# Entering the second attention layer: chunk-wise first query stack, moved value tiles, ramp work in half pieces

### What is the reference?

```python
x = _L0_xattn_ref(ctx_2048, x, mask, ...)          # (4, 512, 512)
q = x @ Wq + bq                                    # 32 heads of 16
k = ctx @ Wk + bk                                  # 8 heads of 16, 1601 rows
v = ctx @ Wv + bv
scores = jnp.einsum('bkgld,bksd->bkgls', q, k) * scale + mask
attn = softmax(scores); out = einsum(attn, v) @ Wo + bo
x = out + x; x = (x - mean) * rsqrt(var + eps) * gamma + beta
```

### Which lines change?

Value tiles 4 and 5 go before and behind the transposes of x1, tile 8 goes to the ramp, and tiles 6 and 7 stay behind the query matmuls. The first stack is copied in two parts, one for each query chunk, each as soon as its chunk is split; ScalarE issues its share in between its own evictions. The ramp has 18 pieces (a quarter of a query chunk or half a value tile), one after each second A from the second such A on. The value bias of the ramp tiles is added by GpSimd, where it was a matmul. GpSimd computes the low part of the masks before it waits for the placing matrix. ScalarE carries out one exponential ahead of the ramp.

```diff
@@ -89,7 +89,7 @@
 NOSB0 = 8
 NLAST0 = 8
 NW = 6
-EARLY_V, RAMP_V = 4, 4
+EARLY_V, RAMP_V = 4, 5
 RAMP_Q = (2, 3)
 
 WK1_ROW = 1
@@ -108,7 +108,7 @@
 L1_SEMAPHORES = ["wo_in", "maskN_in", "bc_in", "stack_ones", "stack_zeros", "m_full", "a_full", "a_reduced",
                  "nmax", "max_hi", "max_hilo", "b_full", "masked", "exp", "pv", "maskP_bounded", "maskP_hi",
                  "maskP_lo", "copied", "masked_by_pool", "zeros", "sums", "max_plus_hi", "osb", "rsum", "att",
-                 "max_rows", "place_in", "place", "ramp_full", "ramp_done", "queries_split", "var", "rstd", "minus_half", "o_full", "y", "norm", "out"]
+                 "max_rows", "values_biased", "first_q_in0", "first_q_in1", "place_in", "place", "ramp_full", "ramp_done", "queries_split", "var", "rstd", "minus_half", "o_full", "y", "norm", "out"]
 L1_SEMAPHORES += [f"k_in{i}" for i in range(KSLOTS)]
 L1_SEMAPHORES += [f"q_in{i}" for i in range(SLOTS)]
 L1_SEMAPHORES += [f"maskT_in{i}" for i in range(3)] + [f"maskP_in{i}" for i in range(2)]
@@ -452,14 +452,15 @@
 
 def with_ramp(plan):
 
-    work = [("v", t) for t in range(T1 - RAMP_V, T1)]
-    for i, g in enumerate(RAMP_Q):
-        work[3 * i:3 * i] = [("q", g, 0), ("q", g, 1)]
-    out = []
+    work = [("q", g, ko) for g in RAMP_Q for ko in range(KO)] + [("v", t, half) for t in range(T1 - RAMP_V, T1) for half in range(2)]
+    out, n = [], 0
     for item in plan:
         out.append(item)
-        if item[0] == "A" and sum(x[0] == "A" for x in out) % 3 == 0 and work:
-            out.append(work.pop(0))
+        if item[0] == "A" and item[4] and work:
+            n += 1
+            if n > 1:
+                out.append(work.pop(0))
+    assert not work
     return out
 
 
@@ -1081,7 +1082,7 @@
     s_mn1, s_c1, s_low = (sem("l1_" + n) for n in ("maskN_in", "bc_in", "maskP_bounded"))
     s_mp = [sem(f"l1_maskP_in{i}") for i in range(2)]
     s_k1 = [sem(f"l1_k_in{i}") for i in range(KSLOTS)]
-    s_stack = [sem(f"l1_q_in{i}") for i in range(SLOTS)]
+    s_first = [sem(f"l1_first_q_in{j}") for j in range(2)]
     s_w = [sem(f"mid_mlp_w_in{i}") for i in range(NW)]
     s_v, s_vfree, s_s, s_sfree = (sem("mid_" + n) for n in ("v_full", "v_free", "s_full", "s_free"))
     s_pre, s_y, s_ssq, s_rs, s_yn = (sem("mid_" + n) for n in ("pre", "y", "ssq", "rs", "yn"))
@@ -1121,8 +1122,9 @@
         sp.wait_ge(s_split, 4 - EARLY_J)
         copy_keys(sp, kst, k1, 0, s_k1)
         sp.wait_ge(s_zeros, 1)
-        sp.wait_ge(s_split, kq[("Q", 1)])
-        copy_queries(sp, qst, q1, 0, s_stack, (0,))
+        for j in range(2):
+            sp.wait_ge(s_split, kq[("Q", j)])
+            copy_first_queries(sp, qst, q1, 0, j, s_first[j])
 
     @block.gpsimd
     def _(pool):
@@ -1174,6 +1176,10 @@
                 for out in (q1[:, i, 0, :], val[:, m % 2, 0:L]):
                     mm = act.activation(out, src[:, 0:L], ACT.Identity, bias=bqs[:, i:i + 1], scale=D1 ** -0.5)
                 mm.then_inc(s_sfree, 1)
+                if i == 0:
+                    act.wait_ge(s_zeros, 1)
+                act.wait_ge(s_split, m)
+                copy_first_queries(act, qst, q1, 1, i, s_first[i])
 
             elif k == "H":
                 if i >= 2:
@@ -1186,9 +1192,6 @@
                 dst = nTs[0] if k == "T" else x1T
                 act.activation(dst[:, :, i * P:(i + 1) * P], src.rearrange("p (k n) -> p k n", k=KO),
                                ACT.Copy).then_inc(s_sfree, 1)
-        act.wait_ge(s_zeros, 1)
-        act.wait_ge(s_split, kq[("Q", 1)])
-        copy_queries(act, qst, q1, 0, s_stack, (1,))
 
     @block.vector
     def _(dve):
@@ -1263,8 +1266,10 @@
         for q in range(QT):
             dve.wait_ge(s_pre, 2 + QT + q)
             dve.tensor_tensor(x1[:, q, :], acc[:, q, :], xo[:, q, :], ALU.add).then_inc(s_x1, 1)
+        for t in range(EARLY_V, EARLY_V + 2):
+            values(t)
         dve.memset(qst[:, :, :].bitcast(F32), 0.0).then_inc(s_zeros, 1)
-        for t in range(EARLY_V, T1 - RAMP_V):
+        for t in range(EARLY_V + 2, T1 - RAMP_V):
             values(t)
 
     @block.tensor
@@ -1340,12 +1345,14 @@
                 down(f - 1)
         down(NF - 1)
 
+        value(EARLY_V)
         for q in range(QT):
             dst = bank_s(("XT", q))
             pe.wait_ge(s_x1, q + 1)
             for ko in range(KO):
                 mm = pe.transpose(dst[:, ko * P:(ko + 1) * P], x1[:, q, ko * P:(ko + 1) * P], ident[:, :])
             mm.then_inc(s_s, 1)
+        value(EARLY_V + 1)
         pe.wait_ge(s_sfree, na[("XT", QT - 1)])
         pe.wait_ge(s_wq1, 16)
         for g in range(KO - len(RAMP_Q)):
@@ -1379,6 +1386,13 @@
         for half in (0, 64):
             sp.dma_start(kst[half + row:half + row + 16, kv % KSLOTS, 0:N1].bitcast(F32),
                          k1[16 * kv:16 * kv + 16, part, :].bitcast(F32)).then_inc(s_k[kv % KSLOTS], 16)
+
+
+def copy_first_queries(queue, qst, q1, e, j, s_first):
+
+    for row, part in ((0, 0), (16, 0), (48, 1)):
+        queue.dma_start(qst[64 * e + row:64 * e + row + 16, 0, j * L:(j + 1) * L].bitcast(F32),
+                        q1[16 * e:16 * e + 16, j, part, :].bitcast(F32)).then_inc(s_first, 16)
 
 
 def copy_queries(sp, qst, q1, p, s_stack, halves=(0, 1)):
@@ -1413,7 +1427,7 @@
     maskT = [own_T[:, i, :] if i < OWN_T else free[:, 1, (i - OWN_T) * L:(i - OWN_T + 1) * L] for i in range(len(OTHER_KT))]
     maskP = [own_P[:, i, :] if i < OWN_P else free[:, 0, 0:4 * L].bitcast(F32R) for i in range(len(PE_KT))]
     maskP = [x.rearrange("p (b a n) -> p b a n", b=2, a=2) for x in maskP]
-    place = sb("place", [P, 2, P], F32R)
+    place, unused = sb("place", [P, 2, P], F32R), sb("unused", [P, 1])
     placed = keep["tile_b"][:, 3, 0:2 * P].rearrange("p (a n) -> p a n", a=2)
     kst = key_stacks(keep["split_w"])
     qst = keep["qst"]
@@ -1436,6 +1450,7 @@
     s_mp = [sem(f"l1_maskP_in{i}") for i in range(2)]
     s_k = [sem(f"l1_k_in{i}") for i in range(KSLOTS)]
     s_stack = [sem(f"l1_q_in{i}") for i in range(SLOTS)]
+    s_first, s_biased = [sem(f"l1_first_q_in{j}") for j in range(2)], sem("l1_values_biased")
     s_ones = sem("l1_stack_ones")
     s_m = sem("l1_m_full")
     s_a, s_red = sem("l1_a_full"), sem("l1_a_reduced")
@@ -1464,14 +1479,13 @@
     copied, added = order(plan, "C"), order(plan, "D")
     by_pe = order([x for x in plan if x[0] == "B" and masked_by(*x[1:]) == "p"], "B")
     raw = raw_masks(keep)
-    ramp = order(plan, "v", "q")
-    ramp = {x: i + 1 for i, x in enumerate([x for x in ramp if x[0] == "v" or x[2]])}
+    ramp = {x: i + 1 for i, x in enumerate([x for x in plan if x[0] == "v" and x[2] or x[0] == "q" and x[2] == KO - 1])}
     value = keep["tile_b"][:, 3, L:2 * L]
     x1T, wq1, wv1, bv1 = attn, wo, narrow_weights(keep["tile_b"])[1], value_rows(keep)[3]
 
     def n_ramp(burst):
 
-        return max([n for x, n in ramp.items() if x[0] == "v" and x[1] in burst], default=0)
+        return sum(x[0] == "v" and x[1] <= max(burst) for x in ramp)
 
     def scores(n, r):
 
@@ -1533,21 +1547,31 @@
         pool.memset(mhalf[:, :], -0.5).then_inc(s_half, 1)
         pool.memset(mz[:, :, :, :].bitcast(F32), 0.0).then_inc(s_zero, 1)
 
+        def low_masks(i):
+            pool.wait_ge(s_mhi, i + 1)
+            pool.tensor_tensor(maskP[i][:, 1, :, :], raw[i].rearrange("p (a n) -> p a n", a=2), maskP[i][:, 0, :, :].bitcast(F32),
+                               ALU.subtract).then_inc(s_mlo, 1)
+
+        for i in range(len(PE_KT) - RAW_LATE):
+            low_masks(i)
         pool.wait_ge(s_place_in, 16)
         pool.tensor_copy(place[:, :, :], placed).then_inc(s_place, 1)
         for i in range(len(PE_KT) - RAW_LATE, len(PE_KT)):
             pool.wait_ge(s_mp[1], 16)
             pool.tensor_scalar(raw[i], raw[i], LOWEST, None, ALU.max).then_inc(s_low, 1)
-        for i in range(len(PE_KT)):
-            pool.wait_ge(s_mhi, i + 1)
-            pool.tensor_tensor(maskP[i][:, 1, :, :], raw[i].rearrange("p (a n) -> p a n", a=2), maskP[i][:, 0, :, :].bitcast(F32),
-                               ALU.subtract).then_inc(s_mlo, 1)
+            low_masks(i)
         for item in plan:
 
-            if item[0] == "q" and item[2]:
+            if item[0] == "q" and item[2] == KO - 1:
                 g = item[1]
                 pool.wait_ge(s_ramped, ramp[item])
                 pool.tensor_tensor(q1[:, g, 1, :], value, q1[:, g, 0, :].bitcast(F32), ALU.subtract).then_inc(s_q, 1)
+
+            elif item[0] == "v" and item[2]:
+                t, r = item[1], rows(item[1], N1)
+                pool.wait_ge(s_ramped, ramp[item])
+                pool.tensor_tensor(V1[0:r, t, :, 0:D1], V1[0:r, t, :, 0:D1], bv1[0:r, :].rearrange("p (k d) -> p k d", d=D1),
+                                   ALU.add).then_inc(s_biased, 1)
 
             elif item[0] == "G":
                 _, p, t = item
@@ -1566,9 +1590,10 @@
         for i in range(len(PE_KT)):
             act.wait_ge(s_low, i + 1)
```

(34 more changed lines are left out.)

### What did one profiled run look like?

One profiled execution on the slowest core, in us unless ns is written; L12 is line 12 of the kernel. 1 busy time (PEld: TensorE's weight loads), 2 busy tenths in 40 slices (PEclk: granted clock), 3 DMA queues, 4 the chain that ended last, 5 costly groups with the idle time before them and its releaser, 6 DMA issues. The chain is left out here.

```text
span 553.3 us, 9874 instructions; the slowest of 8 cores (548.0 to 553.3 us)
## 1 busy us (share of the span) xinstructions
PE 509.8 (92%) x3500; PEld 338.2 (61%) x3500; DVE 381.0 (69%) x1008; ACT 302.1 (55%) x407; POOL 275.5 (50%) x154
## 2 busy tenths in 40 slices
PE   2699999999899999999989989889999999999893
PEld 1588797887666676664679967564545455454331
DVE  0555225448777877734599845978898998998755
ACT  0422221217656656672232322079999899899970
POOL 0311111207889979993050031438869659677411
PEclk9799999999999999999999989979999999999998
DMA  8941158613635535701967734924042240400000
GB/s 203 282 157 57 59 128 194 181 47 95 137 93 133 139 72 135 207 2 58 272 224 198 238 42 60 182 90 45 17 61 30 32 55 7 46 2 0 2 1 38
DMA packets 27342, 55.64 MB, mean 101 GB/s; under 512 B 4781, under 2 KB 16878, under 8 KB 25374
## 3 DMA queue, kind: packets, MB, share of 16 engines
q1 hardware_dynamic: 20190, 47.75, 37.3%
q10 hardware_dynamic: 7104, 7.26, 4.2%
HBM read 36.11 MB, written 7.02 MB: 78 GB/s over the span
## 5 line engine op out<-in xcount | busy, mean ns | idle before, releaser
L1642 DVE CUSTOM_DVE_ANT_0 tile_b<-l_psR,maskN 128x400 f32<-128x400 f32 (+1 forms) x256 | 132.7, 570 | 19.7 <-PE l_psR L1741 18.7
L1557 POOL TENSOR_TENSOR l_pt<-l_pt,l_maskT 128x1024 f32<-128x1024 f32 x50 | 118.0, 2401 | 53.2 <-ACT l_pt L1597 53.2
L861 DVE TENSOR_REDUCE l_acc<-l_psR 128x1 f32<-128x424 f32 (+1 forms) x160 | 87.2, 590 | 22.1 <-PE l_psR L969 21.6
L706 POOL TENSOR_TENSOR l_pair_sums<-l_pt 128x1024 f32<-128x1024 f32 x31 | 73.7, 2383 | 22.7 <-ACT l_pt L798 22.1
L798 ACT ACTIVATE l_pt<-l_psB 128x1024 f32<-128x1024 f32 x64 | 65.4, 1026 | 26.9 <-PE l_psO L1008 11.8
L1741 PE MATMUL l_psR<-split_w,qst 64*128 64x400 f32 (+1 forms) x256 | 74.3, 417 | 5.5 <-DVE l_acc L1642 2.5
L1612 ACT ACTIVATE l_pt<-l_pt 128x1024 f32<-128x1024 f32 (+1 forms) x73 | 75.6, 1063 | 1.4 <-POOL l_pt L1557 0.4
L1741 PEld LDWEIGHTS l_psR<-split_w,qst 64*128 64x128 f32 x256 | 37.9, 186 | 58.8 <-DVE l_acc L1642 48.5
L697 POOL TENSOR_TENSOR l_tok<-hT,l_tok 128x1024 fp32r<-128x1024 f32 (+1 forms) x9 | 18.3, 2028 | 91.2 <-ACT l_tok L774 91.2
L1794 PE MATMUL l_psO<-l_pt,V 128*32 128x512 f32 (+1 forms) x416 | 58.7, 604 | 0.1
L969 PE MATMUL l_psR<-l_kst,l_qst 128*128 128x424 f32 (+1 forms) x160 | 52.5, 385 | 4.6 <-issue 1.7
(11 more groups left out here) (157 smaller groups left out, 805.0 us busy)
## 6 DMA issues: line engine op xcount, KB each, us to landing
l_kst<-l_later_keys SPq DMA_DIRECT2D x36, 264.1 KB, 4.5
mid_w<-in_w SPq DMA_DIRECT2D x32, 256.0 KB, 4.0
l_later_keys<-tile_c ACTq DMA_DIRECT2D x21, 256.0 KB, 3.8
split_w<-proj SPq DMA_DIRECT2D x48, 100.1 KB, 3.8
l_kst<-proj SPq DMA_DIRECT2D x12, 264.1 KB, 4.3
l_qst<-proj SPq DMA_DIRECT2D x64, 32.0 KB, 2.2
maskN<-in_maskN SPq DMA_DIRECT2D x2, 800.5 KB, 8.8
hT<-in_ctxT SPq DMA_DIRECT2D x2, 800.0 KB, 16.7
```

The source lines that it names most:

```text
L706: pool.tensor_tensor(pair_sums[:, i, :], pt[:, (full - 1) % NPT0, :], pt[:, full % NPT0, :], ALU.add).then_inc(s_pairs, 1)
L861: dve.tensor_reduce(acc[:, h % 2, qt, c:c + 1], psR[:, ring[at] % NR, 0:w], AX.X, ALU.max).then_inc(s_red, 1)
L1557: pool.tensor_tensor(probabilities(n, r), probabilities(n, r), mask_of(t, r), ALU.add).then_inc(s_padd, 1)
L1642: dve.tensor_tensor_reduce(junk[:, n % 2, 0:hi - lo], bank(at)[:, 0:hi - lo], maskN[:, qt % QT, lo:hi], 1.0, -3e38, ALU.add, ALU.max, acc[ ...
```

### What were the times without the change?

| what | value |
|---|---|
| median of 3 runs | 555.46 us (553.74 to 556.75) |
| the profiled execution itself | 555.06 us |
| its span on the slowest core, core 2 | 553.3 us (548.0 to 553.3 over the cores) |
| PE busy | 509.8 us (92%) |
| DVE busy | 381.0 us (69%) |
| ACT busy | 302.1 us (55%) |
| POOL busy | 275.5 us (50%) |
| mean granted TensorE clock of core 2 | 0.981 |

### Faster or slower?

New time over old: 1.0171, so slower.

The changed kernel takes 565.82 us (median of 4 runs, 565.03 to 566.31) against 555.18 us before: a ratio of 1.0171, 95% interval 1.015 to 1.0193. It is slower by 10.6 us, where 1.6 us of gain were forecast.

A forecast was written before the change was run, and what follows sets the result against it. Bounds: the barrier with the filling of the first query stack, then VectorE's row maxima before the first transposed scores. Terms +1.0 + 0.5 - 2.7 - 0.8 + 0.4 = -1.6 us gave 553.9 us, range 550.8 to 556.4.

The forecast's parts named there:

- The issues of ScalarE: Entry of layer 1: copies issued between and behind ScalarE's query evictions bring the first A 1.0 us later, near 339.0.
- The cost of the fallen clock: Start of the ramp: if TensorE's clock falls in some 4 us idle, first pieces cost 0.5 us more, even chance.
- The pieces that fit between two maxima: Ramp, first pair's 32 maxima: half-size pieces after every second A fit between maxima, gaining 2.7 of 3.2 us.
- a clock kept up to the first B: Stretch of 360 to 365 us: TensorE keeps work longer, runs partly at 1.00 instead of 0.50, gaining an estimated 0.8 us.
- less 0.4: End of the ramp: three pieces now between the maxima and the first scores cost 0.4 us.
- The way to the other side: Entry and ramp: barrier 2 us later, clock at half for first 5 us, last pieces delay first scores; ends at 556.8 us.

### Why was the prediction wrong?

The main cause is TensorE's clock. A is a matmul for the row maxima of layer 1, B one for its transposed scores, and the ramp is the work placed between the first As. At the entry of layer 1 TensorE idles for 4.7 to 5.0 us, its granted clock falls from 1.00 (2.4 GHz) to 0.50 (1.2 GHz) in this wait or at most 0.6 us behind it, and the ramp of small pieces then leaves it at 0.50 for 37.6 to 41.0 us in all, until just behind the first B. From the first A to the first B a core needs 34.2 to 34.4 us instead of 23.8. With filler matmuls on both sides of the barrier no core's clock fell, this stretch took 21.9 us, and the kernel 553.5 us instead of 565.8.

- **The issues of ScalarE.** The forecast was that ScalarE, which now issues three copies between its evictions of the two query chunks and three behind them, delays the barrier and turns the earlier end of TensorE's work into idle time: first A 1.0 us later, TensorE idle for 4 us. The mechanism held. The issues take 2.37 and 1.92 us, TensorE idles 4.89 us on the slowest core, and its first A comes 7.5 us behind the end of ScalarE's first eviction of queries, as forecast. From the making of x1 (the sum behind the MLP) to the first A a core needs 13.2 us where seven cores of eight had needed 11.8, so 1.3 us more. That the forecast of 1.0 is near this is in part luck: it had compared with core 2, the one core that needed 13.5, since its query matmuls had run partly at half clock; against that core the entry is no longer at all.
- **The cost of the fallen clock: the step that failed.** It was said that if the clock falls, "the first pieces cost more, at an even chance 0.5 us". The fall was foreseen as a possibility, but that it would end within the first pieces was taken for granted. It lasted for the whole ramp and cost 12.5 us against the same ramp at full clock (34.4 against 21.9), or 10.6 against the old ramp (23.8). The profile before did show a recovery on core 2 after less than 4 us of 0.50, but in the query matmuls, which stand back to back; whether the new ramp is as dense was never asked.
- **The pieces that fit between two maxima.** This was reckoned from durations at full clock only: 2.7 us gained in the 32 row maxima of the first pair of heads, 0.8 from a clock kept up to the first B, less 0.4, so 3.1. The maxima were said to have taken 19.2 us, which counted one of the next pair; they took 18.75. On the cores that kept the clock they took 17.0, so this term was 1.7 us and not 2.7. The total was near nonetheless, 3.6 us: 2.0 up to the first B (23.85 to 21.88) and 1.6 behind it (191.4 to 189.8), of which the second had no term of its own beyond the 0.8. At 0.50 a round of two A matmuls and a piece takes 1.78 us where VectorE needs 1.0, so TensorE sets the pace and the gain is turned round.
- **The way to the other side** named the right causes (the late barrier, the clock at half) but put the clock at half for the first 5 us only, and so came to 556.8 us, far short of 565.8.
- **Which half of the change does it.** Both are bad by themselves. The new entry with the old form of the ramp (whole tiles and half chunks, each third A) has the same idle stretch and a ratio to before of 1.0108: its clock comes back within some 5 us of the first A on six cores, after 10.8 and 16.7 us on two. The new ramp behind the old entry has only 1.7 to 1.8 us of idle time, and a ratio of 1.0148: seven of eight cores fell and stayed down. With the idle stretch filled ahead of the barrier alone, TensorE idled 0.8 to 1.0 us there, hardly longer than in the kernel before (0.8 to 0.9), where no core fell; yet three of eight did. The old ramp put a dense piece right behind the third A; the new one starts with four A matmuls and a wait of 0.60 on VectorE between them.
- **Stays low, or stays high.** With a burst of 12 useless matmuls behind the barrier, after the same idle stretch, the clock was back by the end of the burst (4.25 us on core 0), and the ramp then ran at 1.00 on all cores: 557.0 us. So behind dense work the ramp does not lower the clock; behind a wait its opening can, since in the two runs with short waits the cores fell 1.5 to 3.1 us behind the first A. The Trainium skill, "TensorE: Matmul & The Clock Gate", in its part on the HAM clock gate, says that the throttled state is the default and that activity releases it; the traces agree in part: the dense burst did release it, but the ramp did not, although the profile counts TensorE busy for 37.29 of 38 us at 0.50. Its section "HAM oscillation — how this bites in real kernels" tells of waits that throttle the engine again before each tile; here one wait was enough, since the ramp behind it did not release the clock.

What stays open: why the ramp at 0.50 does not bring the clock back, although the profile counts TensorE as busy in nearly all of it. The old form of the ramp did bring it back, but the two forms differ in the size of the pieces and in how many A matmuls stand between them, and no run varied one of the two alone. Whether a given core falls after a short wait (with the new ramp behind the old entry core 3 did and core 7 did not, with the same 1.7 us and 0.60 us of idle time) was not settled either. The early table load and the bias by GpSimd were not tried alone; with the clock kept, the whole change showed no loss.

### What carries over to other kernels?

Ahead of moving work away from TensorE's last stretch before a barrier, ask what it does there instead: TensorE was through 2.7 us sooner (8.3 us behind the making of x1 instead of 10.9), the barrier came later, and the idle stretch of 0.9 us became one of 4.9; the work behind it then took 34.4 us instead of 21.9. Ask then whether the work behind it is dense enough to bring the clock back, since thin pieces that just fit between another engine's steps at full clock may leave it at half clock, as they did here for over 37 us. A few matmuls of no use on both sides of the wait are a cheap test and a cheap remedy: here 24 of them took 12.3 us off. And a copy issued by an engine that also evicts costs this engine its issue time, 0.6 to 0.8 us each here (three in 1.92 and in 2.37 us).

### What was not expected of the hardware?

The same stream of instructions has two lasting speeds. From the first A to the first B the new ramp took 21.8 to 21.9 us or 32.8 to 34.4 us and nothing between, sometimes on cores of one chip in one execution, depending on whether the clock had fallen by 3.1 us behind the first A. With filler ahead of the barrier alone, the one execution of six in which no core fell took 551.6 us; the others, in which three to five of the eight fell, took 563.6 to 565.3, about as long as the changed kernel with all eight down: the slowest core sets the time.
